# Decoder layer with routed experts: expert tiles in the order of the batch pair in which they begin, last-stage groups placed between expert slots

## The chip, the cores and the metric

The kernel runs on one core of a Trainium2 chip. The metric is device microseconds (us) of one execution, as the median of a few runs. TensorE multiplies matrices, VectorE, ScalarE and GpSimd work on rows of 128 partitions, SyncE only issues transfers. In the profile they are PE, DVE, ACT, POOL and SP. Each engine takes its instructions strictly in the order in which they are written for it; the kernel sets every wait between engines by hand, with semaphores.

## The reference

A decoder layer on 32 batches of 256 rows of 256 float32 values: self-attention, cross-attention over 120 context rows, and a feed-forward step with 8 experts, of which each row uses two. A layer norm follows each residual sum.

```python
def _L0_ffn_ref(x, router_w, w1, w2):
    logits = x_flat @ router_w.T
    probs = jax.nn.softmax(logits, axis=-1)
    weights, indices = jax.lax.top_k(probs, TOP_K)
    hidden = jax.nn.relu(jnp.einsum('nc,ecf->nef', x_flat, w1))
    out_all = jnp.einsum('nef,efc->nec', hidden, w2)
    sel = jnp.take_along_axis(out_all, indices[:, :, None], axis=1)
    out = jnp.sum(sel * weights[:, :, None], axis=1)
    return out.reshape(B, T, C)
x = _layernorm(x + _L0_attn_ref(...), axis=-1)
x = _layernorm(x + _L0_xattn_ref(x, ctx_1024, mask_BxSxS2_bf1, ...), axis=-1)
x = _layernorm(x + _L0_ffn_ref(x, ...), axis=-1)
return x
```

## The kernel before

A **pair** is two batches (512 rows), and there are 16 pairs. The pairs run through attention, cross-attention and routing in a software pipeline. The order of each engine's work in it is written out by hand in tables: `PE_ORDER`, `DVE_ORDER` and so on for the repeated part, `PE_TAIL`, `DVE_TAIL`, `POOL_TAIL`, `SP_TAIL` for the end, where the last pairs mix with the first expert tiles.

Routing sends each row twice, once for each of its experts, to that expert's list in DRAM (`lists`, the trace's `expert_rows`), by indirect transfers that GpSimd issues (`send_rows`). The expert stage works on **slots**: a slot is a tile of 256 rows of one expert's list. There are 71 of them. Which expert and which row of the list a slot has is not known ahead, so VectorE computes a small table from the counts: `early_tables` for the first 18 slots, when 14 pairs have been routed, and `late_tables` for the others, when all have. Slots 0 to 17 stand in the tail tables between the last pairs; slots 18 to 70 run in `b_passes`. In both, the slots go through expert after expert.

A slot takes these steps. SyncE reads the table and loads the rows (`load_rows`, six buffers). TensorE transposes them (`b_rows_T`), ScalarE and VectorE split them in a head and a rest (VectorE L1515) and do the same with the expert's w1 (ScalarE L1106, VectorE L1521). TensorE multiplies by w1 (`b_up`), ScalarE and VectorE split the result (VectorE L1526), TensorE multiplies by w2 (`b_down`), and VectorE weights the result and adds the row itself (L1533, L1535). GpSimd then sends 2 x 128 rows to their place in the `results` buffer in DRAM (`b_send`, L1637, two indirect transfers). In pass n of `b_passes` an engine does the first step for slot n, the second for slot n - 1 and the third for slot n - 2.

The **last stage** starts when all 71 slots have been sent: 16 groups of two batches. For each, SyncE loads both contributions of each row (`load_sums`, two transfers of 512 KB), GpSimd adds one batch (L1651) and VectorE the other (L1561), VectorE takes mean and variance (L1568, L1571, L1573), GpSimd the inverse root (L1660), VectorE the shift (L1578), ScalarE normalises (four instructions, L1137) and issues the store. There are four buffers for groups in flight.

## Time and profile before

| | us |
|---|---|
| median of 3 runs | 1241.49 (1240.48 to 1242.83) |
| the profiled execution, its own time | 1238.99 |
| span in its trace, first to last instruction | 1236.9 |
| TensorE busy | 1035.4 (84%) |
| VectorE busy | 913.2 (74%) |
| ScalarE busy | 832.5 (67%) |
| GpSimd busy | 418.8 (34%) |

The span is shorter than the execution's own time by what lies around the first and the last instruction. Shares over the whole span mix stages with different limits: the attention pipeline up to about 840 us, a mixed stretch up to about 941, the expert stage up to 1153 and the last stage. So they are read stage by stage. A row of a timeline gives the start, the duration, the engine and line, and in square brackets the idle time before it with what ended that.

### The profile page before, as it was taken

Reading aid. Unit: us, or ns where it says so; the run is one execution under the profiler, and the core shown is the slowest. Engines: PE = TensorE matmul, PEld = TensorE weight load, DVE = VectorE, ACT = ScalarE, POOL = GpSimd, SP = SyncE. Lnnn points to the kernel's source line nnn. Section 1 sums busy time; section 2 is a strip of 40 time slices with the busy share of each in tenths; the row PEclk is TensorE's granted clock in tenths of the full one; section 3 lists DMA queues with packets and bytes.
Section 4 is the critical chain, followed back from the end, with each engine's and each line's share of the span. In section 5 each row is a group of like instructions: output and inputs, shape, how many; then the busy total and the mean of one; then the engine's idle time right before and its main releaser. Section 6 shows DMA issues by size and latency. Waiting matters only on the chain.

```text
span 1236.9 us, 33761 instructions
## 1 busy us (share of the span) xinstructions
PE 1035.4 (84%) x10984; PEld 853.6 (69%) x10985; DVE 913.2 (74%) x2604; ACT 832.5 (67%) x2543; POOL 418.8 (34%) x418
## 2 busy tenths in 40 slices
PE   3357999999999999999999999998796999999200
PEld 2335676777777767777677777775586999999200
DVE  3526587787786867868778778686878888888555
ACT  1545778878888788788887888876553555555145
POOL 0001022330431413414233043141256655555555
PEclk9568999999999999999999999998998999999655
DMA  3040000110101101101011010101336555554696
GB/s 106 1 154 27 2 28 27 44 55 11 53 34 35 53 13 48 59 11 53 26 41 54 11 53 34 44 28 64 96 99 206 156 159 164 156 163 149 225 386 247
DMA packets 59911, 104.33 MB, mean 84 GB/s; under 512 B 14224, under 2 KB 23184, under 8 KB 59856
## 3 DMA queue, kind: packets, MB, share of 16 engines
q1 hardware_dynamic: 39392, 59.37, 15.7%
q0 software_dynamic: 12960, 35.54, 7.9%
q10 hardware_dynamic: 7504, 8.73, 2.0%
q8 instruction: 30, 0.49, 0.2%
q14 instruction: 25, 0.20, 0.1%
HBM read 55.47 MB, written 48.14 MB: 84 GB/s over the span
## 4 chain that ended last, share of the span: by engine, by line
PE 67%; DVE 13%; ACT 6%; issue 6%; DMA 4%; POOL 3%; DVEq 0%; SPq 0%; ACTq 0%; POOLq 0%
PE bank L635 40%; PE bank L695 4%; ACT bank L1026 3%; PE bank L725 3%; PE bank L844 3%; DVE sb_nmax L1241 3%; PE bank L758 2%; PE bank L943 2%; PE bank L874 2%; PE bank L720 2%; POOL sb_pads L1651 2%; PE bank L864 1%; PE bank L889 1%; DMA sb_self_rows<-in_x 1%; PE bank L645 1%
## 5 line engine op out<-in xcount | busy, mean ns | idle before, releaser
L635 PE MATMUL bank<-sb_split_area 128*128 128x256 f32 (+1 forms) x1728 | 302.2, 328 | 14.3 <-DVE sb_split_area L1208 12.3
L635 PEld LDWEIGHTS bank<-sb_split_area 128*128 128x128 f32 x1728 | 253.8, 193 | 52.5 <-issue 19.4
L1026 ACT ACTIVATE bank<-bank,sb_nmax 128x256 f32<-128x256 f32 x512 | 231.4, 460 | 67.2 <-DVE sb_nmax L1241 67.2
L1629 POOL DMA_INDIRECT expert_rows<-sb_x,sb_place x128 | 126.4, 987 | 258.3 <-DVE sb_place L1436 222.1
L1637 POOL DMA_INDIRECT expert_results<-sb_w,sb_bdest x142 | 137.4, 967 | 92.2 <-DVE sb_w L1535 66.1
L1241 DVE TENSOR_REDUCE sb_nmax<-bank 128x2 f32<-128x512 f32 x256 | 158.8, 684 | 8.7 <-PE bank L695 7.9
L1611 POOL TENSOR_TENSOR sb_rstd<-sb_var_eps,sb_minus_half 128x2 f32<-128x2 f32 x64 | 47.9, 751 | 332.0 <-DVE sb_var_eps L1296 332.0
L1044 ACT ACTIVATE sb_w<-bank 128x512 f32<-128x512 f32 x256 | 133.4, 627 | 31.7 <-PE bank L725 31.7
L635 PE MATMUL bank<-sb_qk_area 128*128 128x256 f32 x852 | 120.2, 291 | 8.4 <-DVE sb_qk_area L1521 8.4
L635 PE MATMUL bank<-sb_split_area,sb_bhT 128*128 x852 | 115.9, 286 | 2.3 <-DVE sb_bhT L1526 2.2
L635 PEld LDWEIGHTS bank<-sb_qk_area 128*128 128x128 f32 x852 | 107.2, 192 | 9.0 <-DVE sb_qk_area L1521 8.9
L1026 ACT ACTIVATION_READ_ACCUMULATOR bank<-bank,sb_nmax 128x1 f32 x512 | 112.6, 220 | 0.0
L635 PEld LDWEIGHTS bank<-sb_split_area,sb_bhT 128*128 128x128 f32 x852 | 108.9, 193 | 3.1 <-issue 3.1
L1101 ACT CAST sb_qk_area<-bank 128x512 fp32r<-128x512 f32 x71 | 41.7, 587 | 88.6 <-PE bank L943 88.6
L1081 ACT ACTIVATE bank<-bank,sb_nmaxx 128x120 f32<-128x120 f32 x256 | 86.3, 344 | 13.0 <-DVE sb_nmaxx L1336 13.0
L695 PE MATMUL bank<-sb_qk_area 32*128 32x256 f32 x1536 | 64.8, 300 | 24.9 <-ACT bank L1026 14.1
L695 PEld LDWEIGHTS bank<-sb_qk_area 32*128 32x128 f32 x1536 | 52.4, 190 | 42.6 <-issue 42.6
L1224 DVE SCALAR_TENSOR_TENSOR sb_qk_area<-bank,sb_bqk,sb_qk_area 128x512 fp32r<-128x512 f32 x64 | 45.5, 747 | 46.1 <-ACT sb_qk_area L1001 46.1
L747 PE MATMUL bank<-sb_w,sb_self_rows 128*32 128x256 f32 x1024 | 69.8, 391 | 0.0
L725 PE MATMUL bank<-sb_qk_area 32*128 32x256 f32 x1536 | 68.0, 286 | 0.0
L1137 ACT ACTIVATE sb_pads<-sb_pads,sb_cshift,sb_crstd 128x256 f32<-128x256 f32 x64 | 33.1, 589 | 50.3 <-DVE sb_cshift L1578 50.3
L1605 POOL TENSOR_TENSOR sb_self_rows<-sb_self_rows,sb_bproj 128x1024 f32<-128x1024 f32 x16 | 38.2, 2387 | 78.8 <-DVE sb_chalf L1202 68.4
(191 smaller groups left out, 2049.1 us busy)
## 6 DMA issues: line engine op xcount, KB each, us to landing
sb_self_rows<-expert_rows SPq DMA_DIRECT2D x71, 258.0 KB, 2.8
sb_w<-expert_results SPq DMA_DIRECT2D x32, 512.0 KB, 5.6
...
```

The costliest lines, as they stand in the source:

```text
L635: mm = pe.matmul(dst, lhs(a, c), rhs(b, c), start=(c == 0 and a == b), stop=(c == C - 1 and a == 1))
L695: mm = pe.matmul(bank(("s", arg, r))[:, t * S:(t + 1) * S], qkT[rows, x, g, b * S + t * P:b * S + (t + 1) * P], qkT[rows, y, C + g, b * S: ...
L725: mm = pe.matmul(bank(("z", arg, r))[:, k * S:(k + 1) * S], qkT[rows, x, C + g, b * S + k * P:b * S + (k + 1) * P], qkT[rows, y, g, b * S: ...
L747: mm = pe.matmul(bank(use)[HD * r:HD * (r + 1), g * S:(g + 1) * S], v_sb[:, b * T + k, h * HD:(h + 1) * HD], pT[:, (b * G + g) % 2, r, k * ...
L1026: last = nc.scalar.activation(ps[:, t * S:(t + 1) * S], ps[:, t * S:(t + 1) * S], ACT.Exp, bias=nmax[:, b, t, h:h + 1], accum_out=esum[:, ...
L1044: nc.scalar.activation(pT[:, (b * G + g) % 2, r, :], bank(use)[:, :], ACT.Exp).then_inc(*freed(use))
L1081: last = nc.scalar.activation(ps[:, n * M:(n + 1) * M], ps[:, n * M:(n + 1) * M], ACT.Exp, bias=nmaxx[:, b, i, g, t:t + 1], accum_out=esum ...
L1224: nc.vector.scalar_tensor_tensor(qkT[:, 1, j, :], bank(("qk", j))[:, :], bqk[:, j:j + 1], qkT[:, 0, j, :], ALU.add, ALU.subtract).then_inc ...
L1241: nc.vector.tensor_reduce(nmax[:, b, :, R * g + r], bank(use)[:, :].rearrange("p (t s) -> p t s", t=T), AX.X, ALU.max, negate=True).then_i ...
L1611: nc.gpsimd.tensor_tensor(rstd[:, k, b * T:(b + 1) * T], var_eps[:, k, b * T:(b + 1) * T], minus_half[:, :], ALU.pow).then_inc(ready, 1)
L1629: pool.indirect_dma_start(lists, bass.IndirectOffsetOnAxis(ap=place[:, i, k:k + 1], axis=0), x2[:, k, i, :], None).then_inc(rows_sent, 16)
L1637: pool.indirect_dma_start(results, bass.IndirectOffsetOnAxis(ap=bdest[:, s, t:t + 1], axis=0), by[:, s % SENDS, t, :], None).then_inc(by_s ...
```

## The change

Four things change together. First, the order of the expert tiles: both tables now sort tiles by the pair in which a tile is complete (early) or begins (late), and within a pair by expert. For that VectorE keeps the counts after every pair (`filled`) and works on 112 or 128 columns, one per pair and expert, on all partitions, with a running sum in seven steps (`bucket_ends`); the partition p of the result holds slot p, and a small transfer by SyncE brings it into one row (`load_table`), for which TensorE, ScalarE and VectorE wait (`table_loaded`).

Second, a group of the last stage needs only the slots before `done_before(p)`, so its steps are placed between slots: `PLACE[p]` is 29, 32, ... 71 and 74, and each engine's steps of group p follow the slot steps of a pass at a fixed distance from it. Third, both additions of a group are GpSimd's, and the loaded rows go to other buffers. Fourth, `b_passes` is written out for all slots and no longer a loop, and the transposes of slots 0 and 1 (`rT`), a mask load and the new table load take other places in the tail tables.

```diff
-    ("zx", 1, 14), ("pvx", 1, 14), ("wo", 0, 14), ("vx", 0, 15), ("wo", 1, 14), ("rT", 0, None), ("rT", 1, None),
-    ("x1_T", 0, 15), ("x2_T", 0, 14), ("x1_T", 1, 15), ("x2_T", 1, 14), ("kx", 0, 15), ("qx", 0, 15), ("lgT", 0, 14),
+    ("zx", 1, 14), ("pvx", 1, 14), ("wo", 0, 14), ("vx", 0, 15), ("wo", 1, 14), ("x1_T", 0, 15), ("x2_T", 0, 14),
+    ("rT", 0, None), ("x1_T", 1, 15), ("rT", 1, None), ("x2_T", 1, 14), ("kx", 0, 15), ("qx", 0, 15), ("lgT", 0, 14),
...
+    ("tabload", 1, None), ("load", 11, None), ("load", 12, None), ("load", 13, None), ("load", 14, None),
+    ("load", 15, None), ("load", 16, None), ("load", 17, None),
...
-        def b_passes(engine, stages):
-            with engine.Fori(EARLY // RING, SLOTS // RING - 1) as i:
...
+        def b_passes(stages, work):
+
+            work = sorted(work, key=lambda w: w[0])
+            for n in range(EARLY, USED + 2):
                 for k, stage in enumerate(stages):
                     if stage is not None and n - k < USED:
                         stage((n - k) // RING, (n - k) % RING)
+                while work and work[0][0] <= n:
+                    work.pop(0)[1]()
+            for _, call in work:
+                call()
+
+        def done_before(p):
+
+            return min(USED, max(EARLY + E, TOPK * TOK // ROWS * (p + 1) + E - 1))
+
+        PLACE = [max(EARLY + E + 3 + 3 * p, done_before(p) + 3) for p in range(C_GROUPS)]
...
+            def load_table(part):
+                sp.wait_ge(table_ready, part + 1)
+                sp.dma_start(tab[0:1, part, :, :].rearrange("o n x -> o (n x)"), slot_int[0:SLOTS, part, :])\
+                  .then_inc(table_loaded, 16)
+                sp.wait_ge(table_loaded, 16 * part + 16)
...
-                    sp.wait_ge(table_ready, 2)
+                    load_table(0)
...
+            def load_sums(p, j):
+                q = p % CQ
+                if p >= CQ:
+                    sp.wait_ge(csum_ready[j], p - CQ + 1)
+                sp.dma_start(cy_units[q * CB + j].rearrange("p (k f) -> p k f", k=TOPK), result_batches[p * CB + j])\
                   .then_inc(cy_loaded[q * CB + j], 16)
 
-            for n in range(CQ):
-                for j in range(CB):
-                    load_sums(n, j)
-            for n in range(C_GROUPS):
-                if n + CQ < C_GROUPS:
+            issued = 0
+            for n in range(EARLY, USED + 1):
+                while issued < C_GROUPS and (PLACE[issued] + 2 <= n or n == USED):
+                    for k in range(SENDS):
+                        sp.wait_ge(by_sent[k], 16 * T * len(range(k, done_before(issued), SENDS)))
                     for j in range(CB):
-                        sp.wait_ge(csum_ready[j], n + 1)
-                        load_sums(n + CQ, j)
+                        load_sums(issued, j)
+                    issued += 1
+                if n < USED:
+                    sp.wait_ge(bempty[4 + n % 2], (n - RING) // 2 + 2)
+                    load_rows(n, n % RING)
...
+            work = []
+            for p in range(C_GROUPS):
+                work += [(PLACE[p] + 4.2, lambda p=p: c_norm(p, 0)), (PLACE[p] + 5.2, lambda p=p: c_norm(p, 1)),
+                         (PLACE[p] + 6.2, lambda p=p: c_store(p))]
+            b_passes([b_rows_T, b_up, None], work)
...
+                nc.vector.tensor_tensor(filled[:, bass.ds(p, 1), :].rearrange("p o e -> p (o e)"), list_end[:, :], list_at,
+                                        ALU.subtract).then_inc(filled_ready, 1)
...
+            def bucket_tiles(n, add):
+
+                then(nc.vector.tensor_scalar(tiles_i[:, 0:n], filled[:, :, :].rearrange("p a e -> p (a e)")[:, 0:n], float(add),
+                                             None, ALU.add))
+                then(nc.vector.tensor_scalar(tiles_i[:, 0:n], tiles_i[:, 0:n], ROWS.bit_length() - 1, None,
+                                             ALU.logical_shift_right))
+                then(nc.vector.tensor_copy(tiles[:, E:E + n], tiles_i[:, 0:n]))
...
+            def bucket_ends(n):
+
+                at = NBK // 2
+                then(nc.vector.tensor_tensor(sizes[:, 0:n], tiles[:, E:E + n], tiles[:, 0:n], ALU.subtract))
...
+                shift, k = 1, 1
+                then(nc.vector.tensor_copy(ends[:, 1, at:at + n], sizes[:, 0:n]))
+                while shift < n:
+                    then(nc.vector.tensor_tensor(ends[:, 1 - k, at:at + n], ends[:, k, at:at + n],
+                                                 ends[:, k, at - shift:at + n - shift], ALU.add))
+                    k, shift = 1 - k, 2 * shift
+                assert k == 0
+                return k
...
+            def slot_rows(n, k, part):
+
+                at = NBK // 2
+                then(nc.vector.tensor_scalar(starts[:, n:n + 1], ends[:, k, at + n - 1:at + n], -float(ROWS), None,
+                                             ALU.mult))
+                then(nc.vector.tensor_tensor(sizes[:, 0:n], tiles[:, 0:n], starts[:, 0:n], ALU.subtract))
+                then(nc.vector.tensor_scalar(starts[:, 0:n], sizes[:, 0:n], float(ROWS), None, ALU.mult))
+                then(nc.vector.tensor_scalar(here[:, 0:n + 2], ends[:, k, at - 1:at + n + 1], slot_here, None, ALU.is_le))
+                then(nc.vector.tensor_tensor(here[:, 0:n + 1], here[:, 0:n + 1], here[:, 1:n + 2], ALU.subtract))
+                then(nc.vector.tensor_tensor(starts[:, 0:n + 1], starts[:, 0:n + 1], here[:, 0:n + 1], ALU.mult))
+                then(nc.vector.tensor_reduce(slot_col[:, part, 0:1], starts[:, 0:n + 1], AX.X, ALU.add))
+                then(nc.vector.tensor_tensor(here[:, 0:n + 1], here[:, 0:n + 1], bucket_e[:, 0:n + 1], ALU.mult))
...
+                n = EARLY_PAIRS * E
+                dve.wait_ge(filled_ready, EARLY_PAIRS)
+                bucket_tiles(n, 0.0)
+                k = bucket_ends(n)
...
+                then(nc.vector.tensor_tensor(starts[:, 0:n], ends[:, k, at:at + n], sizes[:, 0:n], ALU.subtract))
+                then(nc.vector.tensor_scalar(here[:, 0:n], starts[:, 0:n], -1.0, float(EARLY), ALU.mult, ALU.add))
+                then(nc.vector.scalar_tensor_tensor(here[:, 0:n], here[:, 0:n], 0.0, sizes[:, 0:n], ALU.max, ALU.min))
+                then(nc.vector.tensor_reduce(consumed[:, :], here[:, 0:n].rearrange("p (a e) -> p e a", e=E), AX.X, ALU.add))
+                slot_rows(n, k, 0)
...
+                    bucket_tiles(NBK, float(ROWS - 1))
...
+                    then(nc.vector.tensor_tensor(view, view, taken, ALU.subtract))
+                    then(nc.vector.tensor_scalar(tiles[:, E:], tiles[:, E:], 0.0, None, ALU.max))
+                elif step_no == 1:
+                    late[0] = bucket_ends(NBK)
...
+                    then(nc.vector.tensor_tensor(view, view, taken, ALU.subtract))
+                    slot_rows(NBK, late[0], 1)
...
                 if isinstance(g, int):
-                    dve.wait_ge(table_ready, 1 if n < EARLY else 3)
-                e = dve.value_load(tab_e[0:1, bass.ds(n, 1)], min_val=0, max_val=E - 1)
+                    dve.wait_ge(table_loaded, 16 * part + 16)
+                e = dve.value_load(tab[0:1, part, bass.ds(n - EARLY * part, 1), 1], min_val=0, max_val=E - 1)
...
+            def c_stats(p, j):
+                dve.wait_ge(csum_ready[j], p + 1)
+                for i in range(j * T, (j + 1) * T):
+                    nc.vector.bn_stats(cstats[:, p % CQ, i, :], csum[:, p % CQ, i, :]).then_inc(cstats_ready, 1)
+
+            def c_mean(p):
...
+            def c_shift(p):
+                dve.wait_ge(crstd_ready, p + 1)
...
+            work = []
+            for p in range(C_GROUPS):
+                work += [(PLACE[p], lambda p=p: c_stats(p, 0)), (PLACE[p] + 1, lambda p=p: c_stats(p, 1)),
+                         (PLACE[p] + 2, lambda p=p: c_mean(p)), (PLACE[p] + 3.5, lambda p=p: c_shift(p))]
+            b_passes([b_rows_T, b_up, b_down], work)
...
-            b_passes(pool, [None, None, b_send])
-
-
-            def c_sum(n):
-                q = n % CQ
-                if n >= CQ:
-                    pool.wait_ge(cout_stored[q], 16 * (n // CQ))
-                pool.wait_ge(cy_loaded[q * CB + 1], 16 * (n // CQ) + 16)
-                nc.gpsimd.tensor_tensor(csum[:, q, T:2 * T, :].rearrange("p t c -> p (t c)"),
-                                        cy_of[q // 2][:, q % 2, 1, 0, :], cy_of[q // 2][:, q % 2, 1, 1, :],
-                                        ALU.add).then_inc(csum_ready[1], 1)
-
-            c_sum(0)
-            for n in range(C_GROUPS):
-                if n + 1 < C_GROUPS:
-                    c_sum(n + 1)
-                pool.wait_ge(cve_ready, n + 1)
-                nc.gpsimd.tensor_tensor(crstd[:, n % CQ, :], cve[:, n % CQ, :], chalf[:, :], ALU.pow).then_inc(crstd_ready, 1)
+            def c_sum(p, j):
+                q = p % CQ
+                if p >= CQ:
+                    pool.wait_ge(cout_stored[q], 16 * (p // CQ))
+                pool.wait_ge(cy_loaded[q * CB + j], 16 * (p // CQ) + 16)
+                nc.gpsimd.tensor_tensor(csum[:, q, j * T:(j + 1) * T, :].rearrange("p t c -> p (t c)"), cy(q, j, 0), cy(q, j, 1),
+                                        ALU.add).then_inc(csum_ready[j], 1)
+
+            def c_root(p):
+                pool.wait_ge(cve_ready, p + 1)
+                nc.gpsimd.tensor_tensor(crstd[:, p % CQ, :], cve[:, p % CQ, :], chalf[:, :], ALU.pow).then_inc(crstd_ready, 1)
+
+            work = []
+            for p in range(C_GROUPS):
+                work += [(PLACE[p] - 1, lambda p=p: c_sum(p, 0)), (PLACE[p], lambda p=p: c_sum(p, 1)),
+                         (PLACE[p] + 3, lambda p=p: c_root(p))]
+            b_passes([None, None, b_send], work)
...
```

GpSimd, late expert slots. Before, its last passes and the last stage; `expert_results` is a send of a slot, `sb_pads` an addition, `sb_crstd` a root:

```order
L1637 DMA expert_results<-sb_w,sb_bdest 20480x256 x14
L1651 TENSOR_TENSOR sb_pads<-sb_w 128x512 x2
L1660 TENSOR_TENSOR sb_crstd<-sb_cve,sb_chalf 128x4
L1651 TENSOR_TENSOR sb_pads<-sb_w 128x512
L1660 TENSOR_TENSOR sb_crstd<-sb_cve,sb_chalf 128x4
```

After, from slot 26 on:

```order
L1668 DMA expert_results<-sb_w,sb_bdest 20480x256 x44
L1679 TENSOR_TENSOR sb_pads<-sb_a_rows 128x512
L1668 DMA expert_results<-sb_w,sb_bdest 20480x256 x2
L1679 TENSOR_TENSOR sb_pads<-sb_a_rows 128x512
L1668 DMA expert_results<-sb_w,sb_bdest 20480x256 x4
L1679 TENSOR_TENSOR sb_pads<-sb_a_rows 128x512
L1668 DMA expert_results<-sb_w,sb_bdest 20480x256 x2
L1684 TENSOR_TENSOR sb_crstd<-sb_cve,sb_chalf 128x4
```

All additions and roots stood behind the last send; now two additions and a root stand among six sends, and from group to group this repeats.

VectorE, two late slots. Before (two passes of the loop):

```order
L1515 TENSOR_TENSOR sb_qk_area<-bank,sb_qk_area 128x512
L1519 TENSOR_LOAD sb_tab_e
L1519 ISA x2
L1521 ISA
L1521 TENSOR_TENSOR sb_qk_area<-sb_w,sb_qk_area 128x512
L1526 SCALAR_TENSOR_TENSOR sb_bhT<-bank,sb_bhT 128x512
L1533 CAST sb_bdest<-sb_self_rows 128x2
L1535 SCALAR_TENSOR_TENSOR sb_w<-bank,sb_self_rows 128x256 x2
L1515 TENSOR_TENSOR sb_qk_area<-bank,sb_qk_area 128x512
```

After, the same slot work with the steps of two groups behind it:

```order
L1562 TENSOR_TENSOR sb_qk_area<-sb_w,sb_qk_area 128x512
L1567 SCALAR_TENSOR_TENSOR sb_bhT<-bank,sb_bhT 128x512
L1574 CAST sb_bdest<-sb_self_rows 128x2
L1576 SCALAR_TENSOR_TENSOR sb_w<-bank,sb_self_rows 128x256 x2
L1609 SCALAR_TENSOR_TENSOR sb_cshift<-sb_router_T,sb_crstd 128x4
L1596 BN_STATS sb_router_T<-sb_pads 128x6 x2
L1555 TENSOR_TENSOR sb_qk_area<-bank,sb_qk_area 128x512
```

The shift of one group (`sb_cshift`, which waits for a root) and half of the statistics of the next (`BN_STATS`, which wait for an addition) now stand ahead of the next slot's first step.

VectorE, the start of the late table, in the tail. Before:

```order
L1501 CAST sb_tab_pad<-sb_list_end 1x8
L1502 TENSOR_TENSOR sb_count<-sb_list_end,sb_const 128x8
L1503 TENSOR_SCALAR sb_count_i<-sb_count 128x8
L1504 TENSOR_SCALAR sb_ntile_i<-sb_count_i 128x8
L1505 CAST sb_ntile<-sb_ntile_i 128x8
L1506 TENSOR_TENSOR sb_ntile<-sb_ntile,sb_consumed 128x8
```

After:

```order
L1536 CAST sb_tab_pad<-sb_list_end 1x8
L1478 TENSOR_SCALAR sb_here<-sb_filled 128x128
L1480 TENSOR_SCALAR sb_here<-sb_here 128x128
L1482 CAST sb_tiles<-sb_here 128x128
L1540 TENSOR_TENSOR sb_tiles<-sb_tiles,sb_consumed 128x128
L1541 TENSOR_SCALAR sb_tiles<-sb_tiles 128x128
L1487 TENSOR_TENSOR sb_const<-sb_tiles 128x128
```

The chain stands at the same place, with steps over 128 columns where there were 8.

## Rows read from the trace of the kernel before

**Rows 1.** Stage window: length; busy PE, PEld, DVE, ACT, POOL; clock; DMA share; GB/s.

```profile
980.00:1040.00 60.00, 60.00 (x513) 60.00 (x512) 52.86 (x112) 32.62 (x55) 35.64 (x38) 1.00 0.55 161
```

**Rows 2.** Timeline of TensorE, two late slots and one early one.

```profile
895.91 3.00 PE L635 MATMUL bank<-sb_split_area,sb_bhT 128*128 x12 [1.71 <-DVE sb_bhT L1526]
...
1003.29 1.68 PE L635 MATMUL bank<-sb_qk_area 128*128 128x256 f32 x12
...
1006.59 1.67 PE L635 MATMUL bank<-sb_qk_area 128*128 128x256 f32 x12
```

**Rows 3.** Chain of waits at the end of the expert stage: start, length, what.

```profile
1152.94 0.79 DVE sb_w L1535 x2
...
1156.49 2.39 DMA expert_results<-sb_w,sb_bdest
...
1159.01 0.38 SPq L613
```

**Rows 4.** Timeline of GpSimd: a late slot's two sends, then the last stage.

```profile
1011.43 0.96 POOL L1637 DMA_INDIRECT expert_results<-sb_w,sb_bdest  x1 [1.06 <-DVE sb_w L1535]
1012.70 0.96 POOL L1637 DMA_INDIRECT expert_results<-sb_w,sb_bdest  x1 [0.30 <-issue]
...
1163.88 1.26 POOL L1651 TENSOR_TENSOR sb_pads<-sb_w 128x512 f32<-128x512 f32 x1 [6.44 <-DMA sb_w<-expert_results]
...
1172.63 1.29 POOL L1651 TENSOR_TENSOR sb_pads<-sb_w 128x512 f32<-128x512 f32 x1
...
1181.19 1.77 POOL L1651 TENSOR_TENSOR sb_pads<-sb_w 128x512 f32<-128x512 f32 x1 [5.76 <-DMA out<-sb_pads]
...
1226.41 1.77 POOL L1651 TENSOR_TENSOR sb_pads<-sb_w 128x512 f32<-128x512 f32 x1 [1.43 <-DMA out<-sb_pads]
```

**Rows 5.** Groups by line, last stage: line, operation, count, busy, mean ns, idle before.

```profile
L1651 POOL TENSOR_TENSOR sb_pads<-sb_w 128x512 f32<-128x512 f32 x16 | 25.6, 1603 | 29.7 <-DMA out<-sb_pads 20.7 <-DMA sb_w<-expert_results 8.9
L1660 POOL TENSOR_TENSOR sb_crstd<-sb_cve,sb_chalf 128x4 f32<-128x4 f32 x16 | 17.7, 1104 | 0.6 <-DVE sb_cve L1573 0.4
```

**Rows 6.** Timeline of VectorE: one slot without waits, and what follows it.

```profile
923.37 0.68 DVE L1515 TENSOR_TENSOR sb_qk_area<-bank,sb_qk_area 128x512 fp32r<-128x512 f32 x1
923.97 0.67 DVE L1521 TENSOR_TENSOR sb_qk_area<-sb_w,sb_qk_area 128x512 fp32r<-128x512 f32 x1
924.56 0.68 DVE L1526 SCALAR_TENSOR_TENSOR sb_bhT<-bank,sb_bhT 128x512 fp32r<-128x512 f32 x1
925.16 0.30 DVE L1533 CAST sb_bdest<-sb_self_rows 128x2 int32<-128x2 f32 x1
925.23 0.86 DVE L1535 SCALAR_TENSOR_TENSOR sb_w<-bank,sb_self_rows 128x256 f32<-128x256 f32 x2
926.02 0.17 DVE L1379 TENSOR_REDUCE sb_nlmax<-bank 128x4 f32<-128x32 f32 x1
```

**Rows 7.** Timeline of VectorE in the last stage.

```profile
1172.71 1.23 DVE L1578 SCALAR_TENSOR_TENSOR sb_cshift<-sb_cmv,sb_crstd 128x4 f32<-128x4 f32 x1
...
1174.58 1.40 DVE L1568 BATCH_NORM_STATS2 sb_cstats<-sb_pads 128x6 f32<-128x256 f32 x4
...
1176.37 0.15 DVE L1578 SCALAR_TENSOR_TENSOR sb_cshift<-sb_cmv,sb_crstd 128x4 f32<-128x4 f32 x1
...
1181.14 0.69 DVE L1561 TENSOR_TENSOR sb_pads<-sb_w 128x512 f32<-128x512 f32 x1 [4.62 <-DMA out<-sb_pads]
```

**Rows 8.** One line of VectorE: duration ns least/median/most, first and last start.

```profile
L1533 DVE CAST sb_bdest<-sb_self_rows x71: 147/169/1743, 900.8 to 1152.8; 128x2 int32<-128x2 f32 x71
```

**Rows 9.** DMA issues of the page: count, KB each, us to landing.

```profile
sb_self_rows<-expert_rows SPq DMA_DIRECT2D x71, 258.0 KB, 2.8
```

**Rows 10.** Timeline of VectorE around both table chains.

```profile
848.12 0.16 DVE L1482 TENSOR_TENSOR sb_count<-sb_list_end,sb_const 128x8 f32<-128x8 f32 x1
...
853.08 0.17 DVE L1492 TENSOR_TENSOR sb_consumed<-sb_consumed,sb_ntile 128x8 f32<-128x8 f32 x1
...
892.06 0.22 DVE L1432 TENSOR_TENSOR sb_place_k<-sb_chosen,sb_place_e 128x64 f32<-128x64 f32 x1
...
932.26 0.16 DVE L1501 CAST sb_tab_pad<-sb_list_end 1x8 int32<-1x8 f32 x1
...
939.24 0.15 DVE L1533 CAST sb_bdest<-sb_self_rows 128x2 int32<-128x2 f32 x1
```

**Rows 11.** Who waited for whom, 835 to 950 us: total, times, longest.

```profile
PE bank L635 <- DVE sb_qk_area L1521: 8.4, 2, 7.9
...
PE bank L855 <- DVE sb_ctxT L1322: 2.9, 1, 2.9
```

222 lines of the change are left out of this document (82 added, 140 removed), and 4 rows, old and new, of the table ACT_TAIL.

## The prediction

> **What bounds the kernel now.** I read the stage windows first. In the steady expert stage (980 to 1040 us) TensorE is busy for all 60 us at full clock, VectorE for 52.9, ScalarE for 32.6 and GpSimd for 35.6 [rows 1]: this stage is bound by TensorE. Next the timeline: one expert slot starts its 12 "up" matmuls 3.30 us after the slot before [rows 2], so three slots take 9.90 us. Then the end of the expert stage in the chain of waits: VectorE has evicted the last slot at 1152.94 + 0.79 = 1153.73 [rows 3], and the span ends at 1236.9: 83.2 us in which TensorE has no work and only the last sends and the 16 groups of the last stage run.
>
> The change lays 15 of the 16 groups beside the expert slots, one group per three slots. What matters is how much room the three other engines have in 9.90 us, and which waits are passed on.
>
> **Part 1: the last stage leaves the end.** Of the 83.2 us this stays after the last slot's eviction: two sends by GpSimd, one starting 1.27 us after the other (2.5), and about 1.0 that GpSimd may be behind; landing of the last send 2.4; from SyncE's first issue of a result load to GpSimd's first add on loaded rows 4.9 (1159.01 to 1163.88); the root of the group before, 1.0; and the run from the last add to the span's end, 1226.41 to 1236.9, 10.5 [rows 3, 4]. The sum is 22.3, so **60.9 us go**. The bounds are 19 (both halves loaded sooner, GpSimd not behind) and 27 (GpSimd two slots behind): 56 to 64.
>
> **Part 2: what the groups cost between the slots.** GpSimd: a slot's two sends occupy it 2 x 1.27 us, since the second starts 1.27 after the first although nothing else holds it [rows 4]; three slots are 7.62. A group adds two 128x512 additions (VectorE did one of them before) and one root: by the means of the last stage 2 x 1.60 + 1.10 = 4.30 [rows 5]. That is **11.92 us against 9.90**: GpSimd becomes the bound. With undisturbed additions of 1.26 [rows 4] it is 7.62 + 2.52 + 1.10 = 11.24, with additions of 1.77, the slowest of them, 12.26.
>
> VectorE: one slot without waits takes 2.65 us (923.37 to 926.02) [rows 6], three take 7.95; a group's statistics, from the first bn_stats to the end of the shift, take 1.94 (1174.58 to 1176.52) [rows 7]. That is 9.89, just inside 9.90, but only if nobody holds it up. The trace shows that GpSimd's additions do: the shift of 0.15 us lasted 1.23 when it started 0.08 after an addition, and ended with it [rows 4, 7]; the cast of two columns takes 0.17 at the median and 1.74 at the longest [rows 8]; and an addition lasted 1.77 and not 1.26 when a VectorE subtraction of two SBUF tiles had begun 0.05 before it [rows 4, 7]. In a slot two VectorE instructions can be hit this way, the w1 subtraction (both inputs in SBUF) and the small cast; the other four read PSUM. If half of a group's 4.30 us of GpSimd work holds VectorE up, VectorE takes 9.89 + 2.15 = 12.04. So both engines come out near 12, and they wait for each other: GpSimd sends only what VectorE evicted, and VectorE now waits in its own order for the additions (bn_stats) and for the root (shift), with all its slot work queued behind those waits and TensorE behind that. I take GpSimd's 11.92, that is 2.02 us per three slots. Additions run from slot 28 to slot 71: 43 / 3 = 14.3 times, **28.9 us**. Bounds: 11.24 - 9.90 = 1.34 gives 19, 13.0 (12.0 and 1.0 of mutual waits) gives 44; 0 if TensorE stays the bound.
>
> Of that rule on the shared port the Trainium skill says, in SBUF — State Buffer, section "Who interferes with whom", that a VectorE instruction with two SBUF inputs contends with a GpSimd instruction that reads SBUF, and that the one that came second is blocked in full. The lengths of rows 4 and 7 agree with it.
>
> ScalarE: it idles 27.4 of those 60 us [rows 1], some 4.5 in three slots; a group's four normalisations (half a microsecond each) fit, and if that cover is gone they delay the next cast of the row transposes. SyncE: two 512 KB loads per group stand ahead of the row loads in its queue. Row loads land in 2.8 us [rows 9] and are issued four slots (13 us) before use; DMA was busy 0.55 of the time in the expert stage [rows 1]. I cost this at 0.
>
> **Part 3: the tables.** VectorE writes both slot tables as chains in which each step waits for the one before. Early: 24 steps from 848.12 to 853.25, 5.1 us. Late: 24 from 932.26 to 939.24, 7.0 us [rows 10]. After, each has 30 steps, 24 of them over 112 or 128 columns. A step over 8 columns starts every 0.20; one over 64 columns takes 0.22 where 8 take 0.17 [rows 10], so I take 0.30 for 112 and 0.32 for 128. Early: 24 x 0.30 + 6 x 0.20 = 8.4, **+3.3**. Late: 24 x 0.32 + 6 x 0.20 = 8.9, **+1.9**. Both lie on the path: TensorE waited 2.9 us for the step behind the early chain and 7.9 us behind the late one [rows 11]. The table now goes through a DMA that SyncE waits for, ahead of load 0 and of load 11; the row transposes of slots 0 and 1 stand later in TensorE's and ScalarE's order, and row load 11 is needed some 10 us after its issue. I cost that DMA at 0; without that cover it would cost about the 2.4 to 2.8 us of a landing, twice. One more 8-column subtraction per pair: 16 x 0.08 (they start that far apart when unchained) = 1.3, 0 where VectorE waits anyway; I take **1.2**. Sum of the part 6.4; bounds 1 (wide steps as short as narrow ones) and 11.
>
> **Sum.** -60.9 + 28.9 + 6.4 = -25.6 on the profiled execution's own time of 1238.99, so 1213.4. The median of the runs is 2.5 above that execution: **1216**.
>
> **Rivals.**
> GpSimd has more room than its rows tell: additions overlap with the writing of the next send's descriptors, TensorE stays the bound and part 2 is about 0. For it: GpSimd idles 24.4 us of the 60 [rows 1]. Against: the second send never started earlier than 1.27 after the first. Time: 1216 - 29 = 1187. The Trainium skill, in Perfetto Trace Analysis, section "GPSIMD Engine Instruction", calls a GpSimd span in a profile unreliable and asks for start-to-start spacings; the sends here are counted by spacing, the additions by span.
>
> The port decides, and the change makes the kernel **slower**: every addition and root is met by VectorE and holds it up in full. VectorE then needs 9.89 + 4.30 = 14.19 per three slots, 4.29 more than now, 61 us in all: 1241.5 - 60.9 + 6.4 + 61 = 1248. It turns slower from (60.9 - 6.4) / 14.3 = 3.8 us per three slots. For it: the two lengthened rows. Against: only 0.85 of the 2.65 us of slot work on VectorE is exposed, and a hold-up in the time that VectorE waits anyway costs nothing. That the second comer is blocked in full is the rule of SBUF — State Buffer in the Trainium skill again; by it this is the upper end.
>
> TensorE loses its clock: when it waits, the granted clock can fall. After a wait of 1.71 us 12 matmuls took 3.00 us, and not 1.68 [rows 2]. One or two such bursts per group are 1.3 to 2.6 us, 19 to 38 in all: 1235 to 1254. Against: a wait of 0.7 us per slot is shorter than that one.
>
> The groups are not hidden at all, since additions wait for results that are sent late: 1241.5 + 6.4 = 1248 at most, 1240 if a few groups get through. Against: for groups 1 to 12 the results that they need are sent three slots or more before the place of their loads; only the first and the last three have less.
>
> **How the numbers follow.** Forecast 0.63 (1203 to 1231), TensorE stays the bound 0.12, the port in full 0.08, the clock 0.11, not hidden 0.06. The range leaves out about one in ten on each side: 1198 to 1238. Below 1239.0 (0.2%, about what a measurement of this kernel can tell) lie the forecast, the first rival and about 0.08 of the clock's and the last one's: faster 0.83, within 0.2% 0.05, slower 0.12.
>
> **What would show it.** Part 1: some 20 to 27 us from TensorE's last matmul to the end, with one or two groups in it. Part 2: a slot period of about 3.9 to 4.1 us from slot 28, GpSimd with almost no idle time there, VectorE's bn_stats waiting for GpSimd's additions; additions between 1.26 and 1.8 us. Slots 18 to 27 should keep 3.30. Part 3: early and late chains of 8 to 9 us, TensorE's wait behind the late one near 10. It is wrong if the period stays at 3.3 (first rival), passes 4.5 (port), if the granted clock drops below 0.9 in the expert stage (clock), or if row transposes wait for row loads.

## The result, and the profile after

The median fell from 1240.57 us to **1236.19 us** (12 runs each; 1230.45 to 1238.03 for the changed kernel). The ratio is 0.9953 with a 95% interval of 0.9936 to 0.9971: faster by about 4.4 us, where 24.6 were forecast. The profiled execution took 1230.68 us (span 1228.8), 8.3 less than the profiled one of before. Of the 12 times four lie at 1230 to 1232 us, the profiled one among them, with a mean granted clock of 0.956 to 0.957, and eight at 1233 to 1238 us with 0.947 to 0.951; none of the eight was profiled, so what sets them apart stays open.

First the stage windows; the columns are those of [rows 1], and the second window is the stretch in which slots and groups run side by side:

```profile
980.00:1020.00 40.00, 40.00 (x342) 40.00 (x342) 34.76 (x74) 22.03 (x37) 23.25 (x25) 1.00 0.52 153
1040.00:1180.00 140.00, 112.72 (x909) 107.25 (x908) 122.89 (x303) 79.18 (x142) 108.98 (x97) 1.00 0.73 241
1206.00:1228.80 22.80, 0.00 (x0) 0.00 (x0) 5.96 (x20) 6.22 (x12) 9.75 (x9) 0.55 0.38 138
```

Up to 1020 us, ahead of slot 28, TensorE is busy all the time as in [rows 1]. From 1040 us it is busy for 112.72 of 140 us, at full granted clock (1.00). GpSimd is busy for 108.98. Who waited for whom in these 140 us (total, times, longest):

```profile
PE bank L652 <- DVE sb_qk_area L1562: 27.2, 21, 1.9
POOL expert_results L1668 <- DVE sb_w L1576: 16.6, 12, 1.6
POOL expert_results L1668 <- issue: 13.9, 53, 0.8
DVE sb_router_T L1596 <- POOL sb_pads L1679: 11.2, 10, 1.1
DVE sb_cshift L1609 <- POOL sb_crstd L1684: 5.5, 11, 0.7
DVE sb_qk_area L1562 <- issue: 0.4, 1, 0.4
```

VectorE's row closes: 122.89 busy and 11.2 + 5.5 + 0.4 of waits are 140.0. It has no other idle time: TensorE waits 27.2 us for VectorE, GpSimd waits 16.6 us for VectorE, and VectorE waits only for GpSimd. One group shows how (timeline, VectorE and GpSimd: start, length, engine, line, operation, idle before and its releaser):

```profile
1072.05 0.96 POOL L1668 DMA_INDIRECT expert_results<-sb_w,sb_bdest  x1 [1.38 <-DVE sb_w L1576]
1073.32 0.96 POOL L1668 DMA_INDIRECT expert_results<-sb_w,sb_bdest  x1 [0.30 <-issue]
1073.58 0.16 DVE L1574 CAST sb_bdest<-sb_self_rows 128x2 int32<-128x2 f32 x1
1073.64 0.87 DVE L1576 SCALAR_TENSOR_TENSOR sb_w<-bank,sb_self_rows 128x256 f32<-128x256 f32 x2
1074.31 1.31 POOL L1679 TENSOR_TENSOR sb_pads<-sb_a_rows 128x512 f32<-128x512 f32 x1
1075.65 0.75 DVE L1596 BATCH_NORM_STATS2 sb_router_T<-sb_pads 128x6 f32<-128x256 f32 x2 [1.13 <-POOL sb_pads L1679]
1075.78 0.99 POOL L1668 DMA_INDIRECT expert_results<-sb_w,sb_bdest  x1 [0.17 <-issue]
...
1078.45 1.04 POOL L1684 TENSOR_TENSOR sb_crstd<-sb_cve,sb_chalf 128x4 f32<-128x4 f32 x1
1079.48 1.29 POOL L1679 TENSOR_TENSOR sb_pads<-sb_a_rows 128x512 f32<-128x512 f32 x1
1079.52 1.27 DVE L1609 SCALAR_TENSOR_TENSOR sb_cshift<-sb_router_T,sb_crstd 128x4 f32<-128x4 f32 x1 [0.48 <-POOL sb_crstd L1684]
...
1083.33 0.87 DVE L1576 SCALAR_TENSOR_TENSOR sb_w<-bank,sb_self_rows 128x256 f32<-128x256 f32 x2
...
1084.95 0.96 POOL L1668 DMA_INDIRECT expert_results<-sb_w,sb_bdest  x1 [1.38 <-DVE sb_w L1576]
```

VectorE has evicted a slot and comes to the first bn_stats of a group, but GpSimd must first send that slot and then add: 1.13 us of waiting. A slot later it waits 0.48 for the root, and then its shift, a matter of 0.15 us, is held for 1.27 until the addition that GpSimd starts right behind the root has ended. From root to root, three slots, it is **12.9 us** (1065.56 to 1168.72 for eight distances), against 9.90 before and 11.92 forecast.

The same rows show a path that runs through both engines and closes after three slots. From 1072.05 to the root's end at 1079.49 GpSimd waits for no one (7.44 us: two sends, an addition, two sends, the root, with their issue gaps). Then VectorE goes on from the held shift to the end of the next eviction at 1084.20 (4.71), and GpSimd's next send starts 0.75 after that. The sum is 12.90.

Before slot 28, and at the tables (timeline):

```profile
848.41 0.34 DVE L1478 TENSOR_SCALAR sb_here<-sb_filled 128x112 int32<-128x112 f32 x1
...
856.68 0.17 DVE L1517 CAST sb_slot_int<-sb_slot_col 128x2 int32<-128x2 f32 x1
...
937.70 0.16 DVE L1536 CAST sb_tab_pad<-sb_list_end 1x8 int32<-1x8 f32 x1
...
945.98 0.21 DVE L1517 CAST sb_slot_int<-sb_slot_col 128x2 int32<-128x2 f32 x1
...
1017.54 0.96 POOL L1668 DMA_INDIRECT expert_results<-sb_w,sb_bdest  x1 [1.06 <-DVE sb_w L1576]
```

The two chains take 8.4 us each (848.41 to 856.85; 937.70 to 946.10, the start of the next row), against 5.1 and 7.0 [rows 10], and the send that stood at 1011.43 [rows 4] now starts at 1017.54: 6.1 us later. The end, first as a timeline row and then as the chain of waits (start, length, what):

```profile
1205.31 0.87 DVE L1576 SCALAR_TENSOR_TENSOR sb_w<-bank,sb_self_rows 128x256 f32<-128x256 f32 x2
```

```profile
1210.80 2.72 DMA expert_results<-sb_w,sb_bdest
...
1213.72 3.48 DMA sb_qxT<-expert_results
...
1217.34 1.21 POOL sb_pads L1679
...
1223.43 2.07 ACT sb_pads L1149 x4
```

The last slot is evicted at 1206.18 and the span ends at 1228.8: 22.6 us, where it was 83.2 [rows 3]. So of the profiled difference of -8.3, the tables make +6.1, the end -60.6, and the slots from 28 on the rest: 1206.18 - 1153.73 - 6.1 = **+46.3 us**, where 28.9 were forecast.

### The profile page after: what moved, and what is told of

The parts are those of the page before. It is cut to its first block, busy times and chain, and to the rows that moved or that the text cites. A ratio compares the mean times of both kernels' runs of the same rounds, so it can differ in the third digit from the quotient of the medians.

```text
span 1228.8 us, 33347 instructions
## 1 busy us (share of the span) xinstructions
PE 1040.5 (85%) x10984; PEld 851.3 (69%) x10984; DVE 917.4 (75%) x2618; ACT 831.7 (68%) x2542; POOL 443.9 (36%) x434
## 4 chain that ended last, share of the span: by engine, by line
PE 52%; DVE 20%; issue 10%; ACT 6%; POOL 6%; DMA 3%; DVEq 1%; SPq 0%; POOLq 0%; ACTq 0%
PE bank L652 29%; PE bank L712 4%; POOL expert_results L1668 4%; ACT bank L1044 4%; DVE sb_nmax L1264 3%; PE bank L861 3%; PE bank L775 2%; PE bank L742 2%; PE bank L891 2%; PE bank L737 1%; DVE sb_cshift L1609 1%; PE bank L906 1%; POOL sb_crstd L1684 1%; PE bank L881 1%; PE bank L853 1%
## 5 line engine op out<-in xcount | busy, mean ns | idle before, releaser
L652 PE MATMUL bank<-sb_split_area 128*128 128x256 f32 (+1 forms) x1728 | 301.2, 327 | 16.2 <-DVE sb_split_area L1231 12.9
L1668 POOL DMA_INDIRECT expert_results<-sb_w,sb_bdest x142 | 147.3, 1037 | 74.8 <-DVE sb_w L1576 46.6
L712 PE MATMUL bank<-sb_qk_area 32*128 32x256 f32 x1536 | 64.5, 299 | 25.1 <-ACT bank L1044 14.3
L712 PEld LDWEIGHTS bank<-sb_qk_area 32*128 32x128 f32 x1536 | 52.2, 189 | 42.9 <-issue 42.9
L1125 ACT CAST sb_qk_area<-sb_w 128x512 fp32r x71 | 44.1, 621 | 48.9 <-DVE sb_bhT L1567 43.7
## 6 DMA issues: line engine op xcount, KB each, us to landing
sb_w<-in_L_ffn_w SPq DMA_DIRECT2D x2, 2048.0 KB, 12.1
```

Of the source, the lines that this page charges most:

```text
L652: mm = pe.matmul(dst, lhs(a, c), rhs(b, c), start=(c == 0 and a == b), stop=(c == C - 1 and a == 1))
L712: mm = pe.matmul(bank(("s", arg, r))[:, t * S:(t + 1) * S], qkT[rows, x, g, b * S + t * P:b * S + (t + 1) * P], qkT[rows, y, C + g, b * S: ...
L1668: pool.indirect_dma_start(results, bass.IndirectOffsetOnAxis(ap=bdest[:, s, t:t + 1], axis=0), by[:, s % SENDS, t, :], None).then_inc(by_s ...
```

## The experiments

Theory W: VectorE's own order, with its waits for GpSimd and the time that GpSimd's work holds it up, sets the 12.9 us. The rival, theory G, is the step of the prediction: GpSimd's own amount of work sets it. "Held" below is an operation's length less its usual one. In every kernel the computation is complete; two_roots computes each root once more, into a tile that nobody reads. The edits are shown shortened.

**All of VectorE's group work later (all_later).** For all groups but the last two:

```diff
-(PLACE[p], c_stats(p, 0)), (PLACE[p] + 1, c_stats(p, 1)), (PLACE[p] + 2, c_mean(p)), (PLACE[p] + 3.5, c_shift(p))
+(PLACE[p] + 1, c_stats(p, 0)), (PLACE[p] + 2, c_stats(p, 1)), (PLACE[p] + 3, c_mean(p)), (PLACE[p] + 5.5, c_shift(p))
-(PLACE[p] + 3, c_root(p))
+(PLACE[p] + 4, c_root(p))
-(PLACE[p] + 4.2, c_norm(p, 0)), (PLACE[p] + 5.2, c_norm(p, 1)), (PLACE[p] + 6.2, c_store(p))
+(PLACE[p] + 6.2, c_norm(p, 0)), (PLACE[p] + 7.2, c_norm(p, 1)), (PLACE[p] + 8.2, c_store(p))
```

> For all groups but the last two, VectorE's bn_stats and bn_aggr come one slot later, GpSimd's root one slot later (so that it stands in a pass without an addition), and the shift, the normalisation and the store two slots later. The work is the same on every engine. Theory W (VectorE's waits in its own order for the addition and for the root, and its shift held up by the addition right behind the root, make the 3.2 us that three slots gained): from slot 28 three slots take 11.0 to 11.9 us and not 13.1, the kernel becomes 17 to 30 us shorter, 1205 to 1219 us. Theory G (GpSimd's own work sets the period): nothing is taken off GpSimd, three slots stay at 12.9 to 13.2 us and the time within 4 us of 1236.

Measured: 1215.17 us, ratio 0.9802 (0.977 to 0.9833), three slots 11.55 us. No GpSimd work was taken away and 21 us went: GpSimd's amount of work was not what set the 12.9. What is left in each group of all_later (timeline):

```profile
1071.21 0.96 POOL L1668 DMA_INDIRECT expert_results<-sb_w,sb_bdest  x1 [0.30 <-issue]
1071.63 1.90 DVE L1604 TENSOR_SCALAR sb_cve<-sb_router_T 128x4 f32<-128x4 f32 x1
1072.19 1.30 POOL L1679 TENSOR_TENSOR sb_pads<-sb_a_rows 128x512 f32<-128x512 f32 x1
1073.45 0.68 DVE L1555 TENSOR_TENSOR sb_qk_area<-bank,sb_qk_area 128x512 fp32r<-128x512 f32 x1
```

VectorE waits for nothing any more, but an addition of epsilon over 4 columns (0.17 us usually) that starts within a send lasts 1.90, to the end of the addition behind that send. 9.89 + 1.73 = 11.6.

**One wait at a time (shift_later, stats_later).** The first moves only shift, normalisation and store by one slot, the second only bn_stats and bn_aggr, both for all groups but the last two.

```diff
 shift_later
-(PLACE[p] + 3.5, c_shift(p))
+(PLACE[p] + 4.5, c_shift(p))
-(PLACE[p] + 4.2, c_norm(p, 0)), (PLACE[p] + 5.2, c_norm(p, 1)), (PLACE[p] + 6.2, c_store(p))
+(PLACE[p] + 5.2, c_norm(p, 0)), (PLACE[p] + 6.2, c_norm(p, 1)), (PLACE[p] + 7.2, c_store(p))
 stats_later
-(PLACE[p], c_stats(p, 0)), (PLACE[p] + 1, c_stats(p, 1)), (PLACE[p] + 2, c_mean(p))
+(PLACE[p] + 1, c_stats(p, 0)), (PLACE[p] + 2, c_stats(p, 1)), (PLACE[p] + 3, c_mean(p))
```

> Only the shift (VectorE), the normalisation and the store (ScalarE) of all groups but the last two come one slot later. Theory W: the wait for the root (0.5 us) and the hold-up of the shift (1.1 us) go, the wait of the first bn_stats for the addition stays: 1.6 us of each group's 3.2, three slots at 11.4 to 11.9 us, 17 to 24 us shorter, 1212 to 1219 us. Theory G: 1232 to 1240 us.

> Only the bn_stats and bn_aggr of all groups but the last two come one slot later, the shift stays where it is. Theory W: the wait of bn_stats for the addition (1.1 us, or the cast held up in its place) goes, the wait of the shift for the root and its hold-up stay, 1.1 to 1.5 us of each group's 3.2: 14 to 21 us shorter, 1215 to 1222 us; if VectorE, sooner at the shift, waits there for as much longer, 0. Theory G: 1232 to 1240 us.

Measured: shift_later 1250.77 us, ratio 1.0092 (1.0057 to 1.0126), three slots 14.2; stats_later 1242.69 us, ratio 1.0019 (1.0002 to 1.0037), three slots 13.8. Both are slower than the changed kernel, which neither theory had said (TensorE's granted clock was 0.94 in these 140 us of shift_later and 0.99 in those of stats_later). The clock is not the reason: the groups of shift_later with a mean clock of 1.00 follow each other at 13.9 to 14.5 us, those with 0.88 at 13.9 to 14.6. In shift_later the timeline has these rows:

```profile
1073.08 0.75 DVE L1596 BATCH_NORM_STATS2 sb_router_T<-sb_pads 128x6 f32<-128x256 f32 x2 [1.97 <-POOL sb_pads L1679]
...
1078.87 0.96 POOL L1668 DMA_INDIRECT expert_results<-sb_w,sb_bdest  x1 [0.30 <-issue]
1079.20 1.99 DVE L1574 CAST sb_bdest<-sb_self_rows 128x2 int32<-128x2 f32 x1
1079.86 1.30 POOL L1679 TENSOR_TENSOR sb_pads<-sb_a_rows 128x512 f32<-128x512 f32 x1
```

The wait at the shift is gone, but VectorE now reaches the other half's bn_stats 2 us before the addition, and its cast falls into a send with an addition behind it. In stats_later the shift keeps its wait and its hold, and the cast is held too (VectorE's timeline):

```profile
1071.13 1.26 DVE L1609 SCALAR_TENSOR_TENSOR sb_cshift<-sb_router_T,sb_crstd 128x4 f32<-128x4 f32 x1 [0.83 <-POOL sb_crstd L1684]
...
1078.07 1.97 DVE L1574 CAST sb_bdest<-sb_self_rows 128x2 int32<-128x2 f32 x1
```

So the waits do not add up: time that VectorE saves at one point brings it earlier to the next one, into a longer wait or into a hold. Of these three edits only the one that moved all of them at once paid.

**All groups behind the slots (groups_behind).**

```diff
-PLACE = [max(EARLY + E + 3 + 3 * p, done_before(p) + 3) for p in range(C_GROUPS)]
+PLACE = [USED + 3 + 3 * p for p in range(C_GROUPS)]
```

> The last stage's groups all stand behind the slots again, the new slot tables, the unrolled expert stage and both additions on GpSimd stay. All slots should keep 3.30 us per slot. Against the kernel before: the last eviction 6.1 us later (tables), and a group of the last stage by two additions of 1.3 and a root of 1.04 behind each other, 3.7 to 4.3 us where it was 4.2: 1239 to 1247 us. If the unrolled code cost time of its own, the slots would take over 3.30 us and the time would be above 1247.

Measured: 1237.73 us, ratio 0.9981 (0.9968 to 0.9993), a little below the expected 1239 to 1247. The slots keep 3.30 us to the end, so the unrolled code costs nothing there. The last eviction ends at 1161.7, 8.0 us later than before and not 6.1, and the last stage takes 73.5 us and not 83.2. So the changed code does this stage 9.7 us faster even behind the slots, which was no part of the forecast; whether the additions on GpSimd or the buffers do it was not tried.

**The short operations off VectorE (no_small, after_no_small).** The first is all_later, the second the changed kernel as it is; ScalarE does the cast and the addition of epsilon, and ScalarE, GpSimd and SyncE get the waits that go with it.

```diff
-nc.vector.tensor_copy(bdest[:, s, :], bx[:, s, :, D + 1])
+nc.scalar.copy(bdest[:, s, :], bx[:, s, :, D + 1]).then_inc(bdest_ready, 1)
-nc.vector.tensor_scalar(cve[:, q, :], cmv[:, q, :, 1], 4.0 * EPS, None, ALU.add).then_inc(cve_ready, 1)
+nc.scalar.activation(cve[:, q, :], cmv[:, q, :, 1], ACT.Identity, bias=eps4[:, 0:1]).then_inc(cve_ready, 1)
```

> all_later, and ScalarE takes over the two short VectorE operations that were held up: the cast of a slot's destinations (128x2) and the addition of epsilon (128x4). In all_later three slots take 11.55 us; VectorE needs 9.89 of its own and 1.73 for one such operation that starts in a GpSimd send and ends with the addition behind it, and GpSimd has no idle time either but its issue gaps. Theory H (the hold-up alone sets the 11.55): VectorE needs 9.89 - 0.68 = 9.2, TensorE's 9.90 become the bound, three slots at 9.9 to 10.3, 18 to 23 us shorter than all_later, 1192 to 1197 us. Theory G2 (with the waits gone, GpSimd's six sends, two additions and root are a bound as well): three slots at 11.2 to 11.55, 1210 to 1215 us.

> The changed kernel with its places as they were, and only the cast of the destinations and the addition of epsilon moved from VectorE to ScalarE. Theory W2 (the period follows from VectorE's waits in order for GpSimd, and time saved on VectorE is waited away again): three slots at 12.5 to 13.2 us, 1227 to 1237 us. Theory H2 (the hold-ups of the short operations are the main cost also here): three slots at 11.2 to 11.8, 1209 to 1217 us.

Measured: no_small 1212.18 us, ratio 0.9766 (0.9736 to 0.9795), three slots 11.60, as G2 said. The hold did not go, it moved (timeline):

```profile
1080.65 1.30 POOL L1694 TENSOR_TENSOR sb_pads<-sb_a_rows 128x512 f32<-128x512 f32 x1
1080.81 1.70 DVE L1576 TENSOR_TENSOR sb_qk_area<-sb_w,sb_qk_area 128x512 fp32r<-128x512 f32 x1 [0.33 <-ACT sb_qk_area L1129]
```

Now the w1 subtraction (0.68 usually) is held, and GpSimd is never idle but for its issue gaps: 11.6 us is what two additions, six sends and a root take it. after_no_small gave 1229.64 us, ratio 0.9905 (0.9881 to 0.9929), three slots 12.8, as W2 said: bn_stats waits 1.48 where it waited 1.13. So 0.68 us less work on VectorE shortens the period by 0.1 only: VectorE's amount of work alone does not set it either.

**One addition back to VectorE (one_add, one_add_no_small, after_one_add).** The first two are all_later and no_small with it, the third is the changed kernel with only that.

```diff
-(PLACE[p] - 1, c_sum(p, 0)), (PLACE[p], c_sum(p, 1)),
+(PLACE[p] - 1, c_sum(p, 0)),
 c_stats of VectorE, ahead of the second half's bn_stats
+nc.vector.tensor_tensor(csum[:, q, T:2 * T, :], cy(q, 1, 0), cy(q, 1, 1), ALU.add).then_inc(csum_ready[1], 1)
```

> all_later, and VectorE does the second addition of each group, GpSimd only the first. GpSimd is relieved by 1.47 us per three slots (to 10.1), VectorE gets 0.68 more (10.6). Theory G2 (GpSimd is the bound of all_later): 10.6 us per three slots, 14 us shorter than all_later, 1198 to 1204 us. Theory H (VectorE with one hold-up of 1.7 per group is the bound): 10.6 + 1.7 = 12.3, 11 us longer, 1222 to 1228 us; with a hold-up of a lone addition or send, 0.5 to 1.0, 1208 to 1216 us.

> one_add, and ScalarE does the cast of the destinations and the addition of epsilon. VectorE 9.89 + 0.68 - 0.68 = 9.9 and nothing of it held up but the shift, GpSimd 10.1, TensorE 9.9 per three slots: 10.0 to 10.5, 15 to 22 us shorter than all_later, 1193 to 1200 us, if both H and G2 hold. If neither is the cause of the 11.55, 1210 us or more.

> The changed kernel with its places as they were, and VectorE does the second addition of each group. GpSimd is relieved by 1.47 us per three slots, VectorE gets 0.68 more work, but its shift has no addition behind the root any more (1.1) and its second bn_stats nothing to wait for. Step of the prediction (GpSimd's throughput sets the period): 12.9 - 1.47 = 11.4 us per three slots, 1209 to 1215 us. Theory W (VectorE's own work, waits and hold-ups): 12.9 + 0.68 - 1.1 = 12.5, 1225 to 1235 us.

Measured: one_add 1218.0 us, ratio 0.9809 (0.9783 to 0.9834), three slots 12.2. The period is H's, though the time is only 2.8 us above that of all_later and not 7 to 13. In the two profiles one_add takes 7.0 us more than all_later from the first root to the thirteenth and wins 1.1 back at the next, and the profiled executions are 5.4 us apart. GpSimd waits for VectorE some twice per group, 29.1 us in these 140, and the cast is held (VectorE's timeline of one_add):

```profile
1085.76 1.68 DVE L1574 CAST sb_bdest<-sb_self_rows 128x2 int32<-128x2 f32 x1
```

after_one_add gave 1225.04 us, ratio 0.9882 (0.9865 to 0.9899), three slots 12.4: W had said 12.5, GpSimd's amount of work 11.4. It is a direct test of the prediction's step, since it takes 1.47 us per group off GpSimd and the period falls by 0.5, the hold of the shift less VectorE's new addition:

```profile
1080.65 0.16 DVE L1619 SCALAR_TENSOR_TENSOR sb_cshift<-sb_router_T,sb_crstd 128x4 f32<-128x4 f32 x1 [0.48 <-POOL sb_crstd L1694]
1080.73 0.69 DVE L1598 TENSOR_TENSOR sb_pads<-sb_a_rows 128x512 f32<-128x512 f32 x1
...
1081.45 0.75 DVE L1606 BATCH_NORM_STATS2 sb_router_T<-sb_pads 128x6 f32<-128x256 f32 x2
```

The path through both engines, read after these runs, gives the same: from the root's end to the second bn_stats it is 0.84 us here and 1.31 in the changed kernel, so 12.4. The addition that left GpSimd was on this path only by its hold on the shift, which VectorE's own addition replaces. In after_no_small the path loses one cast, 0.07 us from start to start, so 12.8.

one_add_no_small, with both causes lowered, gave 1204.12 us, ratio 0.9701 (0.9669 to 0.9734), three slots 10.85, a little above the expected 10.0 to 10.5 (and 1193 to 1200 us), since the shift is still held by 0.74.

**More work for GpSimd, a second profile, and the best version (two_roots, after_again, shift_clear).**

```diff
 two_roots, against all_later
+nc.gpsimd.tensor_tensor(spare[:, p, :], cve[:, p % CQ, :], chalf[:, :], ALU.pow)
 shift_clear, against one_add_no_small
-(PLACE[p] + 5.5, c_shift(p))
+(PLACE[p] + 6.5, c_shift(p))
-(PLACE[p] + 6.2, c_norm(p, 0)), (PLACE[p] + 7.2, c_norm(p, 1)), (PLACE[p] + 8.2, c_store(p))
+(PLACE[p] + 7.2, c_norm(p, 0)), (PLACE[p] + 8.2, c_norm(p, 1)), (PLACE[p] + 9.2, c_store(p))
```

> all_later, and GpSimd computes each root (128x4) a second time into a tile that nobody reads: 1.04 us more GpSimd work per three slots, nothing more for VectorE. Theory G2 (in all_later GpSimd has no room left): three slots at 12.5 to 12.8 us and not 11.55, 14 to 18 us longer than all_later, 1229 to 1234 us. If only VectorE's own work and its one hold-up set the 11.55: within 4 us of 1215.

> The changed kernel once more, for a second profile. Its 12 times lie at 1230 to 1234 (five) and 1236 to 1238 (seven), and the first profile is one of the short ones: nine of its groups follow each other at 12.9 us and one at 13.9. If the two kinds differ by how VectorE and GpSimd fall into step, a profile of a long one shows more than one distance of 13.8 between groups and the same slots before 28; if they differ elsewhere (tables, tail), the distances are the same.

> one_add_no_small, and the shift (with normalisation and store) one slot later still, so that it no longer starts beside GpSimd's addition, which held it for 0.74 us of each group's 10.84. If every hold-up that VectorE meets lengthens the period by its own length: 10.1 us per three slots, 8 to 11 us shorter, 1193 to 1197 us; TensorE's own 9.90 are then nearly the bound. If another short wait takes its place (as between the changed kernel and shift_later): 10.5 to 11.2, 1200 to 1210 us.

two_roots: 1225.47 us, ratio 0.9899 (0.988 to 0.9917), three slots 12.3. Of the added 1.04 us 0.8 came through, between the two expectations: once the waits are gone GpSimd has little room, and some of its sends, 1.48 us long in all_later, now take 0.96. after_again: 1231.15 us, as short as the first profile and much like it, with eleven distances of 12.9 and one of 13.9. The 13.9 is a group in which the cast lasts 1.69 us and bn_stats does not wait. Six more of these would make the 6 us up to the longest times, and TensorE's lower mean clock there may be cause or effect; this stays open.

shift_clear: **1198.26 us, ratio 0.9665 (0.9651 to 0.9679)**, the best version, with three slots at 10.6. The period is that of the second expectation (10.5 to 11.2), the time lies between the two. The shift, moved for all groups but the last three, is free (0.14); two w1 subtractions per group are held in its place, by 0.47 each:

```profile
1081.88 0.14 DVE L1632 SCALAR_TENSOR_TENSOR sb_cshift<-sb_router_T,sb_crstd 128x4 f32<-128x4 f32 x1
...
1089.28 1.31 POOL L1704 TENSOR_TENSOR sb_pads<-sb_x 128x512 f32<-128x512 f32 x1
1089.42 0.65 DVE L1569 TENSOR_TENSOR sb_qk_area<-bank,sb_qk_area 128x512 fp32r<-128x512 f32 x1
1090.00 1.15 DVE L1576 TENSOR_TENSOR sb_qk_area<-sb_w,sb_qk_area 128x512 fp32r<-128x512 f32 x1
```

All of it in one table, from one group of each trace. VectorE's own work is 9.89 [rows 6, 7], 0.68 more with an addition and 0.68 less without the short operations:

| kernel | own | waits | held | sum | measured, three slots |
|---|---|---|---|---|---|
| changed kernel | 9.89 | 1.12 + 0.48 | 1.11 | 12.6 | 12.9 |
| after_no_small | 9.21 | 1.48 + 0.55 | 1.12 | 12.4 | 12.8 |
| after_one_add | 10.57 | 1.12 + 0.48 | 0 | 12.2 | 12.4 |
| stats_later | 9.89 | 0.83 | 1.11 + 1.81 | 13.6 | 13.8 |
| shift_later | 9.89 | 1.97 | 1.83 | 13.7 | 14.2 |
| all_later | 9.89 | 0 | 1.73 | 11.6 | 11.55 |
| two_roots | 9.89 | 0 | 0.75 + 1.61 | 12.3 | 12.3 |
| one_add | 10.57 | 0 | 1.52 | 12.1 | 12.2 |
| no_small | 9.21 | 0.33 (ScalarE) | 1.02 + 0.78 | 11.3 | 11.6 |
| one_add_no_small | 9.89 | 0 | 0.74 | 10.6 | 10.85 |
| shift_clear | 9.89 | 0 | 0.47 + 0.47 | 10.8 | 10.6 |

Where VectorE has no other idle time, these three must add up to its period, so the table is a reckoning and no test, and its sums miss by up to 0.5. What tests the theories are the periods that were forecast before the runs.

## Why the prediction was right or wrong

- **Part 1, the end: right in sum.** -60.9 forecast, -60.6 in the profile. Two of its terms were off and cancel, which is luck: the last send starts 4.6 us after the eviction (3.5 forecast), and from its landing at 1213.52 to the first addition it is 3.8 (4.9 forecast). That the changed code needs only 73.5 us for this stage behind the slots (groups_behind) was not seen. It lowers what the interleaving itself is worth: groups_behind and the changed kernel differ by 1.5 us in their medians.
- **Part 2, the slots: the step that failed.** "I take GpSimd's 11.92, that is 2.02 us per three slots" put the period at the larger of the two engines' sums of work, and what the two engines wait for each other at nothing in the sum. The runs show 12.9, on the path through both: per group VectorE waits 1.60 us for GpSimd and is held up 1.11 by it, and GpSimd waits some 1.5 for VectorE (16.6 in 140 us). Neither engine's amount of work sets it: 1.47 us less on GpSimd gave 0.5 (after_one_add), 0.68 less on VectorE 0.1 (after_no_small), and other places with the same work 1.35 (all_later). In all it is 3.0 per three slots; 14.3 times, that is 42.9. Group 0 adds about 1.9 (its first bn_stats waits 3.0 us and not 1.1, for an addition whose loads land late) and the one group of 13.9 adds 1.0; the sum of 45.8 stands against 46.3 measured, just outside the bounds of 19 to 44. The prediction had both pieces: the hold-ups (2.15 by guess) gave VectorE 12.04, and the mutual waits were named in the same place. But it took the larger of the two engines' sums and put the waits into the upper bound, with 1.0 us. With the order of both engines at hand, the waits could have been worked out from its rows: an addition stands behind two sends that start only when VectorE has evicted, 2.2 + 1.3 us, and VectorE reaches bn_stats after one slot of 2.65.
- **GpSimd's own sum was nearly right for the case that it describes.** Where nobody waits, it takes 11.55 to 11.60 (all_later, no_small; 11.92 forecast). Additions took 1.26 to 1.31 and not 1.60, and sends beside VectorE's work up to 1.48 and not 0.96.
- **Part 3, the tables: right in sum.** 6.4 forecast, 6.1 in the profile (8.0 in groups_behind, up to the last slot); the moved transposes and the mask load are part of this stretch and were not tried by themselves. The early chain is 8.4 as worked out, the late one 8.4 and not 8.9, and the filled operation cost 0.3 and not 1.2; that the sum still fits is partly luck. The table DMA was costed at 0, but slot 0's eviction moved by 5.6, 2.0 more than the end of the chain (3.6); whether the DMA made these 2.0 was not tried.
- **The profiled execution and the median.** They stood 2.5 us apart before, by the three runs that the forecast had (1.6 by the twelve), and 5.5 after; this adds 3 to the miss.
- **Rivals.** The measured 1236 lies inside the clock's range of 1235 to 1254 as well, so the time alone does not part them; the profile does. The clock was 1.00 from 1040 to 1180 us, so that rival fell in the profiled execution; for the eight longer times it is open. TensorE did not stay the bound (112.72 busy of 140). The groups did get in between the slots: of the 32 additions only group 0's (2.3 us) and one at the end (5.6) waited for a load. The port in full did not come either (14.19), but its mechanism is part of the 12.9: 1.11 us of hold per group, next to 1.60 of waits. The Trainium skill, SBUF — State Buffer, section "Who interferes with whom", says of casts and tensor_scalar that they too can need the pair that VectorE shares with GpSimd. The traces agree: a cast lasted up to 2.00 us (0.16 usually), the tensor_scalar 1.90 in all_later (0.17 usually). The prediction had counted the cast but not the addition of epsilon. Row transposes, whose loads were costed at 0 behind the result loads, waited for a row load once, 3.5 us, in the slot of group 0; VectorE's wait of 3.0 falls into the same time, so what it cost by itself is not known. The row of L1561 that the prediction calls a subtraction is VectorE's addition of the other batch; its reading, an addition on GpSimd lengthened by it, stands.
